# An attention loop by single heads instead of pairs of heads, in an eight-core two-layer kernel

### What is the reference?

```python
# x: (4, 1024, 128), float32; 8 heads of 64 in the first attention
xn = _layernorm(x, axis=-1)
x = x + _L0_attn_ref(xn, ...) + _L0_ffn_ref(xn, ...)
xn = _layernorm(x, axis=-1)
x = x + _L1_attn_ref(xn, ...) + _L1_ffn_ref(xn, ...)

# the part of _L0_attn_ref that the change touches
t = tokens * rsqrt(mean(tokens * tokens, -1) + eps) * rms_w
gates = swapaxes(sigmoid(t @ w_gates), -2, -1)[..., None]
q, k, v = (einsum('bnd,hde->bhne', t, w) for w in (wq, wk, wv))
score = einsum('bhie,bhje->bhij', q, k) * scale
attn = softmax(where(causal_mask, -finfo.max, score), axis=-1)
out = einsum('bhij,bhje->bhie', attn, v) * gates
pred_values = einsum('bhne,hed->bnd', out, wo)
```

### What was edited?

The loop takes one head (a "unit" u, 64 in all) in a slot. In slot s TensorE makes the scores of head s + 2, then the values of head s - 1, then the turns of head s. Narrow scores go round three banks, wide ones alternate between two pairs of banks. A narrow head's turns take bank 4 or 7 in alternation, copied by VectorE or ScalarE; a wide head uses both, one half of its blocks each. The gate scales are asked for in the slot of the tile's last head, and turned one slot later, behind values and turns. The extras that used bank 7 in the first half of the loop use bank 3, a few move by a slot, and each engine runs its extras at the end of a slot.

```diff
--- before.py
+++ after.py
@@ -289,56 +288,70 @@
         res = sb("res", [P, CH, D])
 
 
-        def narrow(p):
-            return p < NARROW
-
-
-        def heads_banks(p, hh):
-            return bank(2 * (p % 2) + hh) if narrow(p) else bank(2 * hh, 2)
-
-
-        def parts(p):
-            return 1 if narrow(p) else 2
-
-
-        def parts_before(p):
-            return sum(parts(i) for i in range(p))
-
-
-        def turned_before(p):
-            return 2 * parts_before(p)
-
-
-        def part_of(p, part):
-            n = p // PAIRS + 1
-            middle = n if narrow(p) else (n + 1) // 2
-            return (middle, n) if part else (0, middle)
+        def narrow(u):
+            return u < NARROW
+
+
+        def score_banks(u):
+            return bank(u % 3) if narrow(u) else bank(2 * (u % 2), 2)
+
+
+        def first_parts(u):
+            return (u + 1) // 2 if u <= NARROW else NARROW // 2 + (u - NARROW)
+
+
+        def second_parts(u):
+            return u // 2 if u <= NARROW else NARROW // 2 + (u - NARROW)
+
+
+        def turned_before(u):
+            return first_parts(u) + second_parts(u)
+
+
+        def parts_of(u):
+            return (u % 2,) if narrow(u) else (0, 1)
+
+
+        def tiles_of(u, part):
+            n = u // ROW + 1
+            if narrow(u):
+                return 0, n
+            return ((n + 1) // 2, n) if part else (0, (n + 1) // 2)
 
 
         def turn_bank(part):
             return bank(7 if part else 4)
 
 
-        def weights_of(p, hh):
-            return Pbuf[:, 2 * (p % 2) + hh, :]
-
-
-        def turned_weights(p, hh):
-            return PT[:, 2 * (p % 2) + hh, :]
-
-
-        def scores_in(p):
-            return ([0] if p == 0 else []) + ([p] if not narrow(p) and p < NP else []) + ([p + 1] if narrow(p + 1) else [])
-
-        SLOTS = NP + 2
-
-
-        def last_of(p):
-            return p // PAIRS - 1 if p and p % PAIRS == 0 else None
-
-
-        def out_of(p):
-            return p // PAIRS - 1 if p > PAIRS and p % PAIRS == 1 else None
+        def weights_of(u):
+            return Pbuf[:, u % 4, :]
+
+
+        def turned_weights(u):
+            return PT[:, u % 4, :]
+
+        SLOTS = UNITS + 2
+
+
+        def tile_before(s, after):
+            t = (s - after) // ROW
+            return t if (s - after) % ROW == 0 and 0 <= t < TILES else None
+
+
+        def scales_at(s):
+            return tile_before(s, ROW - 1)
+
+
+        def turned_scales_at(s):
+            return tile_before(s, ROW)
+
+
+        def scaled_at(s):
+            return tile_before(s, ROW + 1)
+
+
+        def out_at(s):
+            return TILES - 1 if s == SLOTS - 1 else tile_before(s, ROW + 2)
 
...
         def out_bank(tile):
-            return bank(7 if tile < 3 else 6)
+            return bank(3 if tile < 3 else 6)
...
-            def copy_turned(p, part):
-                if p >= 2:
-                    act.wait_ge(S("pv_done"), p - 1)
-                act.wait_ge(S("PT_turned"), turned_before(p) + parts(p) + part + 1)
-                first, last = part_of(p, part)
-                act.activation(turned_weights(p, 1)[:, first * P:last * P], turn_bank(part)[:, 0:(last - first) * P],
+            def copy_second_part(u):
+                if u >= 4:
+                    act.wait_ge(S("pv_done"), u - 3)
+                act.wait_ge(S("PT_turned"), turned_before(u + 1))
+                first, last = tiles_of(u, 1)
+                act.activation(turned_weights(u)[:, first * P:last * P], turn_bank(1)[:, 0:(last - first) * P],
                                ACT.Copy).then_inc(S("PTb_copied"), 1)
 
 
-            def exponentials(p, hh):
-                W, u = (p // PAIRS + 1) * P, 2 * p + hh
-                if p >= 2:
-                    act.wait_ge(S("PT_turned"), turned_before(p - 2) + (hh + 1) * parts(p - 2))
+            def exponential(u):
+                W = (u // ROW + 1) * P
+                if u >= 4:
+                    act.wait_ge(S("PT_turned"), turned_before(u - 3))
                 act.wait_ge(S("max_ready"), u + 1)
-                act.activation(weights_of(p, hh)[:, 0:W], heads_banks(p, hh)[:, 0:W], ACT.Exp,
+                act.activation(weights_of(u)[:, 0:W], score_banks(u)[:, 0:W], ACT.Exp,
                                bias=nb[:, u:u + 1], accum_out=rs[:, u:u + 1]).then_inc(S("exp_done"), 1)
 
 
@@ -935,19 +948,17 @@
                 act.activation(Rn[:, :], bank(6), ACT.Copy).then_inc(S("R_ready"), 1)
 
 
-            for p in range(SLOTS):
-                if p:
-                    extras(2 * p - 1)
-                if last_of(p) is not None:
-                    copy_scales(last_of(p))
-                if 1 <= p <= NP:
-                    for part in range(parts(p - 1)):
-                        copy_turned(p - 1, part)
-                if p < NP:
-                    exponentials(p, 0)
-                    exponentials(p, 1)
-                extras(2 * p)
-            extras(2 * SLOTS - 1)
+            exponential(0)
+            for s in range(SLOTS):
+                if s + 1 < UNITS:
+                    exponential(s + 1)
+                if s < UNITS and 1 in parts_of(s):
+                    copy_second_part(s)
+                if turned_scales_at(s) is not None:
+                    copy_scales(turned_scales_at(s))
+                extras(s)
+            extras(SLOTS)
+            extras(SLOTS + 1)
...
-            def turn_part(p, hh, part):
-                pe.wait_ge(S("exp_done"), 2 * p + hh + 1)
-                if hh:
-                    pe.wait_ge(S("PTa_copied"), parts_before(p) + part + 1)
-                elif part and narrow(p - 1):
-                    pe.wait_ge(S("k_placed"), 2 * PAIRS)
-                elif p:
-                    pe.wait_ge(S("PTb_copied"), parts_before(p - 1) + part + 1)
-                first, last = part_of(p, part)
-                for j in range(first, last):
-                    ins = pe.transpose(turn_bank(part)[:, (j - first) * P:(j - first + 1) * P], weights_of(p, hh)[:, j * P:(j + 1) * P], ident[:, :])
-                ins.then_inc(S("PT_turned"), 1)
-
-
-            def scores(p):
-                tile, pair = p // PAIRS, p % PAIRS
-                if not narrow(p):
-                    pe.wait_ge(S("exp_done"), 2 * p)
-                elif p >= 2:
-                    pe.wait_ge(S("exp_done"), 2 * (p - 1))
-                if tile == NARROW // PAIRS:
+            def turn_weights(u):
+                pe.wait_ge(S("exp_done"), u + 1)
+                for part in parts_of(u):
+                    if part:
+                        pe.wait_ge(S("PTb_copied"), second_parts(u))
+                    else:
+                        pe.wait_ge(S("PTa_copied"), first_parts(u))
+                    first, last = tiles_of(u, part)
+                    for j in range(first, last):
+                        ins = pe.transpose(turn_bank(part)[:, (j - first) * P:(j - first + 1) * P], weights_of(u)[:, j * P:(j + 1) * P], ident[:, :])
+                    ins.then_inc(S("PT_turned"), 1)
+
+
+            def scores(u):
+                tile, pair, hh = u // ROW, u % ROW // 2, u % 2
+                if u == NARROW:
+                    pe.wait_ge(S("exp_done"), u)
+                elif u > NARROW:
+                    pe.wait_ge(S("exp_done"), u - 1)
+                elif u >= 3:
+                    pe.wait_ge(S("exp_done"), u - 2)
+                if tile == NARROW // ROW:
                     pe.wait_ge(S("q_placed"), PAIRS + pair + 1)
-                    pe.wait_ge(S("k_placed"), PAIRS + pair + 1)
+                    pe.wait_ge(S("k_placed"), 2 * PAIRS if hh else PAIRS + pair + 1)
+                r = slice(64 * hh, 64 * hh + 64)
                 for c in range(tile // 4 + 1):
                     w = min(512, (tile + 1) * P - c * 512)
-                    for hh in range(2):
-                        r = slice(64 * hh, 64 * hh + 64)
-                        pe.matmul(heads_banks(p, hh)[:, c * 512:c * 512 + w], Qp[r, tile, pair, :],
-                                  K[r, pair, c * 512:c * 512 + w], start=True, stop=c < tile // 4)
-                for hh in range(2):
-                    pe.matmul(heads_banks(p, hh)[:, tile * P:(tile + 1) * P], identb[:, :], causal[:, :],
-                              start=False, stop=True).then_inc(S("scores_done"), 1)
-
-
-            def weighted_values(p):
-                tile, pair = p // PAIRS, p % PAIRS
-                if tile and pair == 0:
+                    pe.matmul(score_banks(u)[:, c * 512:c * 512 + w], Qp[r, tile, pair, :],
+                              K[r, pair, c * 512:c * 512 + w], start=True, stop=c < tile // 4)
+                pe.matmul(score_banks(u)[:, tile * P:(tile + 1) * P], identb[:, :], causal[:, :],
+                          start=False, stop=True).then_inc(S("scores_done"), 1)
+
+
+            def weighted_values(u):
+                tile, pair, hh = u // ROW, u % ROW // 2, u % 2
+                if tile and u % ROW == 0:
```

(157 more changed lines are left out.)

### Where does the old version spend its time?

The page is one execution under the profiler, slowest core; times in us unless marked ns, Lnnn a source line. Parts: engine busy times, 40 slices in busy tenths (PEclk is TensorE's granted clock), DMA queues, the critical chain, the costliest instruction groups (busy, mean ns, idle before and its releaser), DMA issues.

```text
span 365.7 us, 6780 instructions; the slowest of 8 cores (358.5 to 365.7 us)
## 1 busy us (share of the span) xinstructions
PE 283.5 (78%) x2647; PEld 205.3 (56%) x2647; DVE 234.9 (64%) x502; ACT 148.8 (41%) x332; POOL 83.3 (23%) x81
## 2 busy tenths in 40 slices
PE   0598789796898989878699998528768718996963
PEld 0345465463555765656487776515767516895952
DVE  2435734756454566886866669585999798544563
ACT  1224433434343665467534455409372620702011
POOL 1200300008410001815604005010747940000000
PEclk9999758789699999989989999876969975998695
DMA  5860000000000000000000000000000000000011
GB/s 128 174 66 1 2 1 0 2 0 2 0 0 2 3 1 2 0 2 0 2 0 4 3 2 2 0 2 0 0 1 2 4 0 0 3 2 2 2 31 30
DMA packets 9792, 4.34 MB, mean 12 GB/s; under 512 B 5024, under 2 KB 9504, under 8 KB 9760
## 3 DMA queue, kind: packets, MB, share of 16 engines
q1 hardware_dynamic: 9760, 3.89, 5.4%
HBM read 3.37 MB, written 0.52 MB: 11 GB/s over the span
## 4 chain that ended last, share of the span: by engine, by line
PE 55%; DVE 31%; ACT 7%; issue 5%; DMA 1%; SPq 0%; DVEq 0%; ACTq 0%
PE ps_all L1501 8%; PE ps_all L1468 8%; PE ps_all L1485 7%; PE ps_all L1217 6%; PE ps_all L1059 5%; DVE terms L1988 3%; DVE nb L2092 3%; DVE cy L1772 3%; PE ps_all L1299 2%; PE ps_all L1535 2%; DVE Tt L1992 2%; DVE gsb L2075 2%; PE ps_all L1134 2%; PE ps_all L1519 2%; PE ps_all L1174 2%
## 5 line engine op out<-in xcount | busy, mean ns | idle before, releaser
L2092 DVE TENSOR_REDUCE nb<-ps_all 128x1 f32<-128x128 f32 (+7 forms) x64 | 45.3, 750 | 21.3 <-PE ps_all L1488 21.2
L1501 PE MATMUL ps_all<-PT,V 128*64 128x128 f32 x576 | 43.8, 302 | 8.9 <-ACT PT L918 8.7
L1970 DVE COPY PT<-ps_all 128x384 f32<-128x384 f32 (+3 forms) x48 | 25.2, 553 | 38.6 <-PE ps_all L1468 38.5
L927 ACT ACTIVATE Pbuf<-ps_all,nb 128x128 f32<-128x128 f32 (+7 forms) x64 | 47.0, 745 | 4.6 <-DVE nb L2092 4.6
L1468 PE MATMUL ps_all<-ident,Pbuf 128*128 128x128 f32 x288 | 47.6, 295 | 1.2 <-ACT Pbuf L927 1.2
L1501 PEld LDWEIGHTS ps_all<-PT,V 128*64 128x64 f32 x576 | 35.7, 151 | 16.7 <-issue 15.7
L918 ACT ACTIVATE PT<-ps_all 128x384 f32<-128x384 f32 (+3 forms) x48 | 22.1, 489 | 53.5 <-PE ps_all L1468 53.3
L1485 PE MATMUL ps_all<-K,Qp 64*128 64x512 f32 (+3 forms) x192 | 41.6, 539 | 0.1
L1468 PEld LDWEIGHTS ps_all<-ident,Pbuf 128*128 128x128 f32 x288 | 33.4, 149 | 8.3 <-issue 5.1
L1485 PEld LDWEIGHTS ps_all<-K,Qp 64*128 64x128 f32 x192 | 16.6, 195 | 16.8 <-issue 15.5
L1299 PE MATMUL ps_all<-St,Qp 128*128 128x32 f32 x64 | 14.1, 307 | 12.6 <-ACT Qp L817 10.0
(11 more groups left out here) (252 smaller groups left out, 551.9 us busy)
## 6 DMA issues: line engine op xcount, KB each, us to landing
X<-in_L_attn_tokens_dram SPq DMA_DIRECT2D x2, 256.0 KB, 3.8
hT<-in_L_ffn_w_dram SPq DMA_DIRECT2D x2, 256.0 KB, 5.6
kqT<-in_L_attn_wv_dram SPq DMA_DIRECT2D x1, 256.0 KB, 4.5
wq_sb<-in_L_attn_wq_dram SPq DMA_DIRECT2D x1, 256.0 KB, 5.2
wk_sb<-in_L_attn_wk_dram SPq DMA_DIRECT2D x1, 256.0 KB, 6.4
wo_sb<-in_L_attn_wo_dram SPq DMA_DIRECT2D x1, 256.0 KB, 6.1
Tt<-unit_dram SPq DMA_DIRECT2D x1, 256.0 KB, 9.0
out_dram<-res SPq DMA_DIRECT2D x1, 256.0 KB, 4.2
```

The source lines that it names most:

```text
L927: act.activation(weights_of(p, hh)[:, 0:W], heads_banks(p, hh)[:, 0:W], ACT.Exp, bias=nb[:, u:u + 1], accum_out=rs[:, u:u + 1]).then_inc(S ...
L1501: ins = pe.matmul(bank(5)[64 * hh:64 * hh + 64, pair * P:(pair + 1) * P], V[:, j, (2 * pair + hh) * E:(2 * pair + hh + 1) * E], turned_wei ...
L1970: v.tensor_copy(turned_weights(p, 0)[:, first * P:last * P], turn_bank(part)[:, 0:(last - first) * P]).then_inc(S("PTa_copied"), 1)
L2092: v.tensor_reduce(nb[:, u:u + 1], heads_banks(p, hh)[:, 0:W], AX.X, ALU.max, negate=True).then_inc(S("max_ready"), 1)
```

### What were the times without the change?

| | us |
|---|---|
| time, median of 3 runs | 367.29 (366.5 to 367.6) |
| the profiled execution's own time | 367.54 |
| its span, slowest of 8 cores | 365.7 (358.5 to 365.7) |
| TensorE matmul busy | 283.5 (78%) |
| VectorE busy | 234.9 (64%) |
| ScalarE busy | 148.8 (41%) |

### What did the forecast say?

The prediction took TensorE to set the attention loop's pace: 367 us plus 60 us of slower lone matmuls, less 25 us filling existing waits and 16 us of removed waits, gave 386 us, between 368 and 402 us.

### Did it help?

Change in run time: +17.3%.

The kernel takes 431.47 us (median) after the change against 367.0 us before: 1.1732 times as long, 95% interval 1.1659 to 1.1804. One of its four executions, 468.24 us, ran with a lower granted clock on one die (0.78 to 0.84) and is left out of that ratio; the other three have a median of 430.16 us, 63.2 us above before, and what follows compares with these. The prediction's direction was right, its 386 us and its range of 368 to 402 us were far too low.

What follows compares the result with a forecast made beforehand.

Steps and rivals of the forecast that it cites:

- The cause: Attention loop's scores and values: paired halves seem to run side by side; one head alone, without partner, runs at the full-array rate.
- The added matmul time: Attention loop's scores and values, 73,700 columns each: 0.4 ns a column more, some 60 us of TensorE.
- up to 3.4 us: Last tile: the time a pair of heads gains on its 7.4 us slot when matmuls lose their partner.
- what was to come back: Attention loop: 25 us of added matmul time filling existing waits, and 16 us from removed waits, both subtracted.
- 25 us that should fill waits: Attention loop, mostly narrow tiles: about 25 us of the added matmul time fills waits that are there anyway.
- 16 us of removed waits: Tile ends and ahead of values: most of 12.2 us for gate scales goes, half of 7.8 us for copies is kept.
- The 12.2 us for the gate scales: Tile ends: TensorE's waits for gate scales; most should go with scales requested one head-slot earlier and turned after values and turns.
- the wait for the copies: Ahead of the value matmuls: 7.8 us for copies of turned weights, half kept because one head's scores cover a copy less well.
- The strongest way to the other side: Scores and values: a half-array matmul is fast without a partner, only waits count; about 352 us; chance of faster 0.12.

### Why the prediction had the direction right and the size wrong

**The cause was named rightly.** The change makes scores and values by single heads. Each uses only one half of TensorE's array, and two halves ran at the same time only when both had work near each other in the instruction stream with no full-array matmul between. Before, eight score matmuls of 512 columns took 1.99 us, and 32 value matmuls 1.97 us; after, four take 1.98 us and sixteen 1.96 us. Over the kernel the two groups' busy time rose from 41.6 to 79.4 us and from 43.8 to 81.2 us. The proof is the kernel before with its slots and banks kept and full-array work put between the two heads: the groups took 78.9 and 76.6 us, and its cores 406 to 410 us where the granted clock stayed up and 418 to 423 us where it was low early in the loop, against 358 to 366 us for the cores of the kernel before.

**The change costs 63 us (430.2 against 367.0 us): about 43 us for the lone matmuls, less what their length hides of other waits, and 20 us for a new wait at the tile ends.** With that wait taken out of the changed kernel, by one move on VectorE, it took 410.4 us, 43 us above before.

**The added matmul time was sized too low.** The prediction took 0.4 ns a column more and some 60 us in all. The same columns (73,700 of each kind) cost 75.2 us more, 0.51 ns a column. The prediction had read about 1 ns a column for full-array work and 0.48 ns for the pair, and it expected the full-array rate: that is 0.52 ns more and some 77 us. The 0.4 was a discount with no row behind it. For a pair of heads in the last tile it gave up to 3.4 us; scores and values there cost 3.9 us more.

**The failed step is what was to come back.** The prediction subtracted 41 us from the added matmul time: 25 us that should fill waits and 16 us of removed waits. In the loop before, TensorE was idle for 29.4 us of 203 us in all, so 41 us were not there to be had in idle time. It was idle for 16.4 us after: 13.0 us came back. 76.0 us more busy time less these 13.0 us make the loop's 63 us. Of the 44 us by which the forecast was short, 28 us lie in this step and 16 us in the matmul time. With the new wait moved out of the way TensorE was idle for 6.4 us, so 23.0 us came back: still not 41.

**A removed wait turned into another.** The 12.2 us for the gate scales went, as forecast, and the wait for the copies fell from 8.7 to 1.3 us. That the earlier request removed the first was not shown: with the heads' matmuls held apart in the kernel before, and the scales asked for and turned where they always were, that wait fell to between 1.4 and 2.4 us as well. And the next tile's first values now come in the slot in which VectorE scales the last tile's rows, behind a maximum that waits for scores. This gave 10.6 us of new waits in seven tile ends. At five of them, on the slowest core, the granted clock fell to 0.50, for 20.4 us in all: 16 values behind a wait of 1.92 us took 3.67 us instead of 1.96 us. With only the scaling moved ahead of the maximum TensorE was idle 10.0 us less and busy 9.0 us less in the loop, and the kernel took 20 us less. The prediction had not looked for who else stood at the tile's end.

**The slots of one head are not the cause.** With that wait gone the changed kernel's cores take 404 to 409 us. The kernel before with the heads' matmuls held apart takes 406 to 410 us on the cores whose clock stayed up. Two very different slot orders with the same lone matmuls come out alike. Putting the values of two heads together again, with the wait gone as well, gave 388.5 us. That the scores' pairing would give the rest was not shown: the one run that paired them within slots of one head took 411.7 us, with 43.7 us of waits for exponentials, so the remaining 21 us above the kernel before are put down to the scores by argument only.

**The strongest way to the other side**, that a half-array matmul is fast by itself, is refuted by the lone matmuls' own times: four of them take as long as eight took in pairs.

### What carries over to other kernels?

Before splitting a loop that alternates between halves of TensorE's array, count those matmuls at the lone rate: the split can double them. The group's busy time per column against that of a full-array matmul at the same clock, here 0.48 ns against about 1 ns, shows beforehand whether two run at once. Cap what you expect to come back by the idle time that the stretch really has, and read that time from the same answer as the busy time. When a wait is moved, follow the next consumer of the same data through every in-order engine, and allow for matmuls at the lower clock behind a wait: here they doubled what the waits cost.

### What did the runs show of the hardware that was not expected?

Two halves overlap also when the program does not alternate. With the scores of one head (four matmuls of 512 columns) ahead of the other's in the kernel before, two still started within 0.02 us, and all eight took 1.99 us. With eight value matmuls of one half ahead of eight of the other, five started 0.11 to 0.16 us apart before the other half's first joined 0.006 us behind the fifth, and 32 took 2.57 us. A partner four matmuls away was still reached, and one eight away joined when it was four away from the one that had just started. With full-array matmuls between, 16 values took 1.96 us and four scores 1.98 us, and the halves did not overlap; for the scores a single mask matmul of 0.23 us stood between the heads. The Trainium skill, "TensorE: Matmul & The Clock Gate", section "The mechanism", says that matmuls start and end strictly in program order. These starts differ: the second head's first score matmul did not wait for the first head's second one, and the next two score matmuls started 0.52 us later. The measurement decides; how deep the chip looks was not tried beyond these two distances.
